# Sending softmax's reciprocal sums through a row in device memory instead of TensorE in a four-layer attention and feed-forward kernel

### What does this kernel compute?

```python
kv = jnp.concatenate([context, latents], axis=1)     # layers 1 and 3; layer 2: the context alone
q, k, v = latents @ Wq, kv @ Wk, kv @ Wv             # 32 heads of 128 on 8 key/value heads
q, k = rms_norm(q, q_norm_w), rms_norm(k, k_norm_w)  # layer 1; layer 2 has rotary tables; layer 3 neither
scores = jnp.einsum('bhgqd,bhkd->bhgqk', qg, k) * scale
probs = jax.nn.softmax(scores.astype(jnp.float32), axis=-1)
out = jnp.einsum('bhgqk,bhkd->bhgqd', probs, v)      # layer 3: 16 heads of 96 on 4
return out @ Wo
```

### What does the change do?

The reciprocals of a quad (128 partitions x 4) are stored by SyncE as one row of 512 numbers in device memory, one of four such rows, behind the quad's sixteen copies. At the start of the next quad SyncE waits until the row has landed and issues a read that repeats it on all partitions, into one of two buffers; then come that quad's sixteen copies. TensorE's transposes, ScalarE's copy and their waits are gone; TensorE's product now waits for VectorE to have read the bank, and VectorE's multiplication for the read.

```diff
@@ -53,6 +53,7 @@
         self.norms = self.turns = self.chained = 0
         self.chain_done = self.sem("chain_done")
         self.attention_sems = {}
+        self.recip_rows = nc.dram_tensor("recip_rows", (4, GROUP * P), F32, kind="Internal").ap()
         self.ps = ctx.enter_context(nc.psum_tensor("psum", [P, 8 * BANK], F32))
         self.x = self.sb("x_state", [P, NT, D])
         self.xn = self.sb("x_normed", [P, NT, D])
@@ -373,7 +374,7 @@
             "q_steps": 2 * H * norm, "q_rows": 2 * H * rope, "q_scaled": H * norm, "q_summed": H * norm,
             "turn_made": self.XN * H, "turn_hi": self.XN * H, "turn_lo": self.XN * H,
             "scored": U, "max_done": U * (norm or rope), "bias_done": U, "exp_done": U, "recip_done": Q,
-            "recip_made": Q, "recip_saved": Q, "p_hi": U, "p_lo": U, "p_blocks": U,
+            "recip_row": 16 * Q, "recip_spread0": 8 * Q, "recip_spread1": 8 * Q, "p_hi": U, "p_lo": U, "p_blocks": U,
             "p_turned0": 256 * len(range(0, Q, 3)), "p_turned1": 256 * len(range(1, Q, 3)),
             "p_turned2": 256 * len(range(2, Q, 3)),
             "pv_done": Q, "o_made": Q, "o_hi": Q, "o_lo": Q, "wo_made": Q, "x_done": Q}
@@ -525,7 +527,7 @@
         c, HD = self.c, self.HD
         if piece == 0:
             self.wait(pe, self.p_turned[q % 3], 256 * (q // 3 + 1))
-            self.wait(pe, self.recip_saved, q + 1)
+            self.wait(pe, self.o_made, q)
             self.wait(pe, self.job_dve, self.NBLK * (q // 2) + self.KVB)
         v = self.v[q // 2 % 4]
         high, low = self.word_parts(self.pT[q % 3][:, piece, :])
@@ -535,16 +537,6 @@
         last = pe.matmul(out, v[1][:, piece, :], high, start=False, stop=piece == self.KB - 1)
         if piece == self.KB - 1:
             last.then_inc(self.pv_done, 1)
-
-    def pe_recip(self, pe, q):
-
-        self.wait(pe, self.recip_done, q + 1)
-        self.wait(pe, self.o_made, q)
-        for h in range(GROUP):
-            i = (4 * q + h) % self.UNITS
-            last = pe.transpose(self.c.bank(4, P, self.HD, at=h * P),
-                                self.recip[:, i:i + 1].to_broadcast([P, self.HD]), self.c.ident[:])
-        last.then_inc(self.recip_made, 1)
 
     def pe_output(self, pe, q, h, s):
         c, HD = self.c, self.HD
@@ -590,8 +582,6 @@
                 self.pe_piece(pe, p)
             if s % 4 == 0:
                 self.pe_value_pieces(pe, s)
-            for q in self.quad_at(s, self.PV - 1):
-                self.pe_recip(pe, q)
             for q in self.quad_at(s, self.PV + 7):
                 self.pe_output(pe, q, 0, s)
                 self.pe_output(pe, q, 1, s)
@@ -684,12 +674,6 @@
         high, _ = self.word_parts(self.probs[u % 3][:])
         act.activation(high, self.E[u % 3][:], ACT.Copy).then_inc(self.p_hi, 1)
 
-    def act_recip(self, act, q):
-
-        self.wait(act, self.recip_made, q + 1)
-        act.activation(self.recip_sb[0:self.HD, :], self.c.bank(4, BANK, self.HD), ACT.Copy)\
-           .then_inc(self.recip_saved, 1)
-
     def act_output_high(self, act, q):
 
         self.wait(act, self.o_made, q + 1)
@@ -757,8 +741,6 @@
             if self.norm:
                 for H in self.half_at(s, 8):
                     self.act_key_rows(act, H)
-            for q in self.quad_at(s, self.PV - 1):
-                self.act_recip(act, q)
             self.act_weights(act, s)
             if 0 <= s < self.U:
                 self.act_prob(act, s)
@@ -876,8 +858,9 @@
     def dve_output(self, dve, q):
 
         made = self.c.bank(4, BANK, self.HD).rearrange("p (i h b) -> p h i b", i=4, h=GROUP)
-        scale, out = (v[0:self.HD, :].rearrange("p (h i b) -> p h i b", i=4, h=GROUP) for v in (self.recip_sb, self.o_sb))
+        scale, out = (v[0:self.HD, :].rearrange("p (h i b) -> p h i b", i=4, h=GROUP) for v in (self.spread[q % 2], self.o_sb))
         self.wait(dve, self.pv_done, q + 1)
+        self.wait(dve, self.recip_spread[q % 2], 16 * (q // 2 + 1))
         self.wait(dve, self.o_lo, q)
         dve.tensor_tensor(out, made, scale, ALU.mult).then_inc(self.o_made, 1)
 
@@ -1020,13 +1003,32 @@
                 dst = self.pT[q % 3][32 * j:32 * j + 32, :, i * P:(i + 1) * P]
                 sp.dma_start(dst, src).then_inc(self.p_turned[q % 3], 16)
 
+    def sp_recip_row(self, sp, q):
+
+        cols = slice(4 * q % self.UNITS, 4 * q % self.UNITS + 4)
+        self.wait(sp, self.recip_done, q + 1)
+        self.wait(sp, self.o_made, q - 3)
+        sp.dma_start(self.c.recip_rows[q % 4].rearrange("(h n) -> n h", h=GROUP), self.recip[:, cols],
+                     allow_slow_non_contiguous=True).then_inc(self.recip_row, 16)
+
+    def sp_recip_spread(self, sp, q):
+
+        self.wait(sp, self.recip_row, 16 * (q + 1))
+        self.wait(sp, self.o_made, q - 1)
+        sp.dma_start(self.spread[q % 2][0:self.HD, :], self.c.recip_rows[q % 4].partition_broadcast(self.HD))\
+          .then_inc(self.recip_spread[q % 2], 16)
+
     def sync(self, sp, loads):
         for dst, src in loads:
             sp.dma_start(dst[:], src).then_inc(self.extra_loaded, 16)
         self.load_qkv(sp, 1)
         self.load_wo(sp, 0)
-        for q in range(self.Q):
-            self.sp_quad(sp, q)
+        for q in range(self.Q + 1):
+            if q:
+                self.sp_recip_spread(sp, q - 1)
+            if q < self.Q:
+                self.sp_quad(sp, q)
+                self.sp_recip_row(sp, q)
 
 
 
@@ -1067,7 +1069,7 @@
             self.blocks = [sb(f"prob_blocks{i}", [P, 4 * KB, GROUP, 32]) for i in range(2)]
             self.pT = [sb(f"pT{i}", [P, KB, GROUP * P]) for i in range(3)]
             self.oT = [pair(f"oT{i}", [P, GROUP * P]) for i in range(2)]
-            self.recip_sb, self.o_sb = c.xn[:, 2, :], c.xn[:, 3, :]
+            self.spread, self.o_sb = [c.xn[:, 2, :], sb("recip_spread", [P, GROUP * P])], c.xn[:, 3, :]
             self.top, self.bias, self.sums, self.recip = (
                 sb(n, [P, self.UNITS]) for n in ("score_max", "exp_bias", "exp_sums", "exp_recip"))
             self.key_rows = [sb(f"key_rows{i}", [P, KB, HD]) for i in range(1 if self.norm else 2)]
```

More of the change, by code:

```diff
@@ L395, in __init__ @@
             s["scored"], s["max_done"], s["bias_done"], s["exp_done"])
-        self.recip_done, self.recip_made, self.recip_saved = s["recip_done"], s["recip_made"], s["recip_saved"]
+        self.recip_done, self.recip_row = s["recip_done"], s["recip_row"]
+        self.recip_spread = [s["recip_spread0"], s["recip_spread1"]]
         self.p_hi, self.p_lo, self.p_blocks = s["p_hi"], s["p_lo"], s["p_blocks"]
```

### What does the profiler show before the change?

How to read it: one execution, slowest core, us unless ns; L and a number is a source line. 1 busy time by engine, 2 the same in 40 slices (tenths; PEclk the granted TensorE clock), 3 DMA queues, 4 the chain that set the end, 5 groups by cost and what they waited for, 6 DMA issues and landing times. The chain is left out here.

```text
span 1764.4 us, 27805 instructions
## 1 busy us (share of the span) xinstructions
PE 1577.8 (89%) x9749; PEld 965.2 (55%) x9880; DVE 1102.9 (63%) x2061; ACT 1038.9 (59%) x1874; POOL 1103.4 (63%) x782
## 2 busy tenths in 40 slices
PE   2788999999999999689889999999976899999668
PEld 0366666666666654344555555555533877764323
DVE  7446666666666675582577777777744575657463
ACT  1338877777778775331365666666641486768241
POOL 6527868677686776443577877678643376657261
PEclk9898999999999999899999999999998999999879
DMA  3214555464554546500245543444441166547500
GB/s 119 113 61 104 129 106 141 89 152 127 106 140 90 115 109 130 185 22 13 95 115 134 136 130 79 133 132 96 102 90 60 46 145 143 115 84 148 170 41 24
DMA packets 245611, 188.32 MB, mean 107 GB/s; under 512 B 23729, under 2 KB 237105, under 8 KB 238305
## 3 DMA queue, kind: packets, MB, share of 16 engines
q1 hardware_dynamic: 241104, 148.27, 36.1%
q10 hardware_dynamic: 4368, 38.28, 5.9%
HBM read 76.35 MB, written 1.05 MB: 44 GB/s over the span
## 5 line engine op out<-in xcount | busy, mean ns | idle before, releaser
L926 POOL TENSOR_TENSOR l1x_probs<-l1x_exp,l1x_probs 128x768 bf16<-128x768 f32 x128 | 233.0, 1829 | 89.2 <-ACT l1x_probs L685 89.1
L926 POOL TENSOR_TENSOR l2x_probs<-l2x_exp,l2x_probs 128x512 bf16<-128x512 f32 x128 | 163.6, 1282 | 68.9 <-ACT l2x_probs L685 68.7
L677 ACT ACTIVATE l1x_exp<-psum,l1x_exp_bias,l1x_q_scale 128x768 f32<-128x768 f32 x128 | 126.6, 989 | 112.9 <-DVE l1x_exp_bias L856 112.5
L31 PE MATMUL psum<-round_weights_hi,context_T_hi 128*128 128x256 bf16 (+1 forms) x640 | 173.9, 272 | 9.7 <-PEq L1467 6.1
L677 ACT ACTIVATE l2x_exp<-l2x_exp,l2x_exp_bias 128x512 f32<-128x512 f32 x128 | 92.3, 721 | 150.4 <-DVE l2x_exp_bias L850 149.7
L854 DVE TENSOR_REDUCE l1x_score_max<-psum 128x1 f32<-128x768 f32 x128 | 121.9, 953 | 92.2 <-PE psum L33 92.1
L33 PE MATMUL psum<-round_weights_hi,context_T_lo 128*128 128x256 bf16 (+1 forms) x640 | 173.8, 272 | 0.0
L32 PE MATMUL psum<-round_weights_lo,context_T_hi 128*128 128x256 bf16 (+1 forms) x640 | 173.8, 272 | 0.0
L936 POOL TENSOR_TENSOR round_weights_lo<-round_weights,round_weights_hi 128x1024 bf16<-128x1024 f32 (+1 forms) x60 | 124.3, 2075 | 66.0 <-ACT round_weights_hi L710 65.9
L926 POOL TENSOR_TENSOR l3x_probs<-l3x_exp,l3x_probs 128x768 bf16<-128x768 f32 x64 | 116.4, 1823 | 48.5 <-ACT l3x_probs L685 48.4
L873 DVE STREAM_TRANSPOSE l1x_prob_blocks<-l1x_probs 128x768 f32<-128x768 f32 x128 | 124.2, 970 | 28.6 <-POOL l1x_probs L926 28.4
(11 more groups left out here) (379 smaller groups left out, 4747.9 us busy)
## 6 DMA issues: line engine op xcount, KB each, us to landing
l1x_pT<-l1x_prob_blocks SPq DMA_DIRECT2D x512, 96.0 KB, 2.3
l2x_pT<-l2x_prob_blocks SPq DMA_DIRECT2D x512, 64.0 KB, 2.0
l3x_pT<-l3x_prob_blocks SPq DMA_DIRECT2D x256, 96.0 KB, 2.3
round_weights<-l_qkv_dram ACTq DMA_DIRECT2D x12, 1536.0 KB, 6.0
l1x_wo_raw<-l_wo_dram ACTq DMA_DIRECT2D x7, 1024.0 KB, 8.2
l2x_wo_raw<-l_wo_dram ACTq DMA_DIRECT2D x7, 1024.0 KB, 8.3
round_weights<-l_qkv_dram SPq DMA_DIRECT2D x4, 1536.0 KB, 10.4
l3f_w_raw<-l_w_dram SPq DMA_DIRECT2D x6, 1024.0 KB, 12.8
```

Source lines behind the costliest of these rows:

```text
L31: pe.matmul(out, lh, rh, start=first, stop=False)
L677: act.activation(E[:], E[:] if self.rope else c.ps[:, lo:hi], ACT.Exp, bias=self.bias[:, i:i + 1], scale=scale, accum_out=self.sums[:, i:i ...
L926: pool.tensor_tensor(low, self.E[u % 3][:], high, ALU.subtract).then_inc(self.p_lo, 1)
```

### How fast was the old version?

| | us |
|---|---|
| median of 3 runs | 1766.47 (1765.92 to 1767.67) |
| the profiled execution's own time | 1766.18 |
| its span in the trace | 1764.4 |
| TensorE busy (matmul) | 1577.8 (89%) |
| VectorE busy | 1102.9 (63%) |
| ScalarE busy | 1038.9 (59%) |
| GpSimd busy | 1103.4 (63%) |
| DMA queue of SyncE, share of 16 engines | 36.1% |

### Faster or slower?

The edit cost 24.3% of the run time.

| | before | after |
|---|---|---|
| time, us | 1766.4 (6 runs, 1765.85 to 1768.95) | 2195.84 (6 runs, 2192.45 to 2203.36) |
| the profiled execution's own time | 1766.18 | 2195.61 |
| its span | 1764.4 | 2193.8 |
| TensorE busy | 1577.8 | 1640.2 |
| granted clock, mean | 0.964 | 0.878 |

The ratio is 1.243, with a 95% interval of 1.2412 to 1.2449: 429 us slower. The forecast was 1750 us, 1728 to 1794.

A forecast was written before the change was run, and what follows sets the result against it. TensorE was taken to bound the first attention, SyncE's in-order queue at 13.7 us a quad the second; about 20 us gained, about 10 lost (part hidden) and about 6 gained sum to 16 us less, 1750 us, range 1728 to 1794.

The forecast's parts named there:

- SyncE's queue as the new limit: Attention stages: store must land before the read is issued, next copies stand behind both; SyncE then needs 13.7 us a quad.
- the floor, 13.7 us: SyncE's time a quad: first attention stays bound by TensorE, gives about 20 us; second loses about 10; third gains about 6.
- The store's landing, estimated at 3.3 us: SyncE's row store: a copy lands in 2.0 us; the store's 512 pieces of 4 B against 128 make it 3.3 us.
- The worst case, 4.3 us and 1790 us: Scattered store lands in 4.3 us, SyncE's quad 14.7 us; second stage loses 40 us; slower by over 0.2%: chance 0.35.
- the other side: The kernel gets slower, most strongly through a scattered store landing in 4.3 us: 1790 us; slower by over 0.2%: chance 0.35.
- Sixteen copies at 9.8 us a quad: SyncE's queue: sixteen copies take 0.60 us each to issue, a few far more, about 9.8 us a quad.
- the forecast's sign: Whole kernel faster, by 16 us; chance 0.57 of faster by over 0.2%, 0.35 of slower by over 0.2%.
- The quad's period before, 16.9, 13.3 and 14.3 us: Time a quad in the three attention stages before, TensorE-bound, from first to last reciprocal turn over 31, 31 and 15 quads.
- TensorE's relief of 0.45 us a quad: Four transposes leave each quad, busy 0.60 us; about 0.45 us of TensorE's time comes free.
- 36 us and 8 us of waits as the ceiling, 1722 us: If nothing else bound, TensorE's relief over 80 quads gives some 36 us and the waits 8 more: 1722 us.
- ScalarE's saved copy was worth little: Attention quads: ScalarE loses an eviction that TensorE waited little for; no size given.

### Why was the prediction wrong?

The main cause of the 429 us is that SyncE, which issues everything in order, waits for its own store of a quad's reciprocals to land before it may issue the next quad's copies, and that this store, 512 pieces of 4 B packed in device memory, takes 8 to 9 us. SyncE then needs 20 to 21 us a quad in all three attentions, where they had taken 16.9, 13.3 and 14.3 us. With the read moved behind the copies and all else kept, the kernel took 1846.2 us instead of 2195.84; with the wait kept and the store made of 16-byte pieces, 1794.37 us.

- **SyncE's queue as the new limit: right, but for one attention only.** The forecast named the store that must land, the read behind it and the copies behind both, and set a floor of SyncE's time under each attention. That is what the trace shows: one period of 20 to 21 us in three attentions of different work. The forecast had the floor, 13.7 us, bind layer 2 alone; it came to bind all three, and layer 1, which was to win 20 us, lost 121.
- **The store's landing, estimated at 3.3 us: the step that failed.** It was put together from a copy's 2.0 us and a small charge for each of the 512 pieces. SyncE waits 8.0 us on average beyond the 0.54 us of the issue, 8.7 us from the store's issue to the read's in layer 2, and alone in an idle queue the store took 9.2 us from issue to landing. The charge was put on the wrong property. The number of pieces hardly matters (512 on-chip pieces of 4 B: 2.0 us; 512 in device memory with 512 B between them: 2.1 us). That they are packed 4 B apart does. The Trainium skill's page "DMA: Bandwidth & Descriptors", section "Specifications", says that below 512 B a DMA engine does a read-modify-write. The packed store agrees with a cost of that kind (9.2 us), but 128 pieces of 16 B landed in 1.8 us and 4-byte pieces 32 B apart in 2.1 us, so small size alone does not bring it. How the pieces share the memory that they are written to is open.
- **The worst case, 4.3 us and 1790 us: too near.** The mechanism of the other side was named, with a price of half the true one. A quantity that no row showed and on which the sign hung was given a range of 1 us; its range should have been several times that, or the chances nearer to even. With 8.5 us in the same sum the floor is 9.8 + 8.5 + 0.6 = 18.9 us a quad; over 31, 31 and 15 quads of 16.9, 13.3 and 14.3 us that is 62 + 174 + 69 us, and the time some 2070 us. The rest, up to 2196, is mostly the next term.
- **Sixteen copies at 9.8 us a quad: too small.** They took 11.6, 11.2 and 11.0 us in the three attentions. In layer 2 these 11.2 us, 8.7 from the store's issue to the read's and 0.4 for the read make 20.3 us, and the measured period is 20.4. The forecast's own figures could have told most of it: in layer 2 before the change SyncE waited 88.8 of 411.0 us for blocks, so 31 quads' copies kept it for 10.4 us each, and by the same division 10.7 and 10.8 in layers 1 and 3. With 10.4 the floor is 14.3 us even with a store of 3.3, layer 2 loses 31 us against 20 won in layer 1, layer 3 wins nothing, and the forecast's sign turns (some 1777 us). Indeed the kernel with a store quicker than forecast, 1.8 us in its median, but the same wait, took 1794.37 us.
- **The quad's period before, 16.9, 13.3 and 14.3 us: too short.** These are means from first to last, and an attention's start and end run faster than its middle (47.4 us for layer 2's first 16 units, 57.2 for the later ones). The steady periods were 18.4, 14.3 and 16.9 us. A floor must be held against these; against 14.3 the floor of 13.7 that was forecast would not have bound even the middle of layer 2.
- **TensorE's relief of 0.45 us a quad: right in the steady part.** With stores and reads left out behind the second quad, and again with quick stores and no wait, 16 units took 71.7, 55.4 and 65.9 us instead of 73.5, 57.2 and 67.7: 1.8 us for four quads in each attention.
- **36 us and 8 us of waits as the ceiling, 1722 us: not reached.** TensorE's waits at the transposes that go away are 4.0, 1.7 and 4.9 us, together 10.6 and not 8. With 16-byte pieces and the read among the copies, the best kernel of this study took 1758.79 us. The steady gain is there, 25.0 us up to the last 15 units of each attention, but some 20 us go where the attentions end. There the last two reads are waited for in layer 2, 9.8 and 9.0 us, and the last sum comes 4 us later after the last softmax bias; with stores and reads left out behind the second quad it doesn't. VectorE's multiplication, in the row's new order, takes 1.05 us instead of 0.66. Whether the ceiling could be had with the ends mended was not tried.
- **ScalarE's saved copy was worth little: consistent.** The kernels without it gained no more in the steady part than TensorE's share explains. It was not tried alone.

Not expected either: TensorE's clock. In layer 2 the mean granted clock fell from 1.00 to 0.84, with pauses of up to 13 us; in one of them it stood at 0.50 (1.2 GHz) over 7 us with a single matmul, and at 0.76 over the next 7 us of work. TensorE was busy 62 us longer in all although it had 320 transposes less. In the changed kernel TensorE still waits in layer 2, 115.7 us for keys alone, so SyncE's period and not the clock sets the time there; what the clock cost in the kernels with less waiting, 0.93 against 0.99 in layer 2 with the read behind the copies, was not tried apart.

### What carries over to other kernels?

A wait in the program of an in-order DMA queue delays all that stands behind it: count the queue's own time a round (the mean time of its issues, plus every landing that it waits for) and hold it against the steady period of the stage, not against a mean over start and end. Put a dependent DMA a few issues behind the one that feeds it, but no later than its reader can bear; and look at the drain, where nothing hides the chain. Before a small value goes through device memory, lay it out so that one partition's numbers are side by side and go as one piece, and measure the store by itself.

### What did the runs show of the hardware?

- A store of 512 pieces of 4 B into device memory took 9.5, 3.6, 2.7, 2.1, 1.9 and 2.0 us (medians of three) with 4, 8, 16, 32, 64 and 128 B between the pieces' starts; 2.1 us at 512 B. The same count on chip took 2.0 us, and the same 2 KB in pieces of 16 B took 1.8 us.
- The issue tells nothing of it: SyncE was free 0.37 us after issuing the 9 us store when nothing else ran, and 0.54 us after it in the attentions.
- A read that repeats one 2 KB row on 128 partitions landed in 3.2 us alone and in 3.0 to 6.7 us in the attentions of the changed kernel. With the read behind the copies and the packed store pending beside it, one took 15.4 us while weights were loaded.
- A quick store is not always quick: among the weight loads of layer 2 one in 16-byte pieces took 8.7 us, against 1.6 us for the one before; copies issued in the same 11 us landed in a median of 8.2 us instead of 2.0 to 2.5. That the loads, which ran on ScalarE's queue, are the reason was not tested.
- Sixteen copies of 64 KB took SyncE 10.2 to 11.6 us to issue in the 24 groups of the changed kernel's layer 2 with nothing on ScalarE's queue beside them, and 11.3 to 14.7 us in the 8 groups with weight loads.
